# Instruction lists of the last feed-forward products, the second attention and the soft mixture of experts in another order

### What is the reference?

```python
def reference(x, ctx_1024, ...):      # x (16, 256, 256), ctx_1024 (16, 77, 256), float32
    x = x + cross_attention_0(layernorm(x), ctx_1024)         # 16 heads of 64, causal, one key and value head
    x = x + gelu(layernorm(x) @ w1 + b1) @ w2 + b2            # 256 -> 1024 -> 256
    # second attention: 16 heads of 16, 77 keys, a bias (q - k) * w_rel[head]
    q, (k, v) = layernorm(x) @ w_q, split(ctx_1024 @ w_kv)
    x = x + (softmax(q @ k.T * SCALE + bias) @ v) @ w_proj
    # soft mixture: 16 experts of 16 slots
    xn = layernorm(x, gamma, beta)
    logits = l2norm(xn) * scale @ l2norm(mu)                  # (256 tokens, 256 slots)
    dispatch, combine = softmax(logits, over tokens), softmax(logits, over slots)
    slot_in = dispatch.T @ xn
    slot_out = gelu(slot_in @ w1[e] + b1[e]) @ w2[e] + b2[e]
    return x + combine @ slot_out
```

### What does the change do?

Helpers are split so that their parts can stand apart (`outputs` by expert half, `add_x` by token half), and the lists are written anew. In the feed-forward, the last `down` products come before the queries of sequence 0. In the attention, the loop with lags becomes an explicit list on each engine: projections stand some entries behind the values that they need, the statistics of sequence 1 stand ahead of the first maxima, the queries of sequence 1 ahead of the fourth scores, and the copies of transposed probabilities go 5 to ScalarE and 3 to VectorE (4 and 4 before). Filler transposes (`stay_warm`) move: 4 at the start of the attention, 6 in the mixture, where 3 and 6 stood around the last projection. In the mixture the links of the two sequences are interleaved in another order. The rest of the diff renames arguments to fit.

```diff
@@ -976,7 +976,9 @@
     def transpose_hidden(self, pe, f, j):
         pe.wait_ge(self.rows_ready, EC * f + j + 1)
-        if j == 1:
+        if j == 0:
+            pe.wait_ge(self.xin_ready[f], 2)
+        else:
             pe.wait_ge(self.comb_ready, f + 1)
@@ -989,17 +991,16 @@
...
-    def outputs(self, pe, f):
-        for j in range(EC):
+    def outputs(self, pe, f, j):
...
@@ -1137,13 +1138,12 @@
...
-    def add_x(self, dve, f):
+    def add_x(self, dve, f, q):
...
@@ -1175,56 +1175,61 @@
     @block.tensor
     def _(pe):
         mix.logits(pe, 0)
+        stay_warm(nc, st, mix.bank_d[0], 6)
+        mix.transpose_logits(pe, 0)
         mix.transpose_x(pe, 1)
-        mix.transpose_logits(pe, 0)
+        mix.transpose_dispatch(pe, 0, 0)
         mix.logits(pe, 1)
-        mix.transpose_dispatch(pe, 0, 0)
         mix.transpose_dispatch(pe, 0, 1)
+        mix.slot_inputs(pe, 0, 0)
         mix.transpose_logits(pe, 1)
-        mix.slot_inputs(pe, 0, 0)
+        mix.slot_inputs(pe, 0, 1)
+        mix.up(pe, 0, 0)
+        mix.transpose_dispatch(pe, 1, 0)
+        mix.up(pe, 0, 1)
         mix.transpose_combine(pe, 0)
-        mix.slot_inputs(pe, 0, 1)
-        mix.transpose_dispatch(pe, 1, 0)
         mix.transpose_dispatch(pe, 1, 1)
-        mix.up(pe, 0, 0)
-        mix.up(pe, 0, 1)
+        mix.transpose_hidden(pe, 0, 0)
         mix.slot_inputs(pe, 1, 0)
-        mix.transpose_hidden(pe, 0, 0)
+        mix.transpose_combine(pe, 1)
+        mix.slot_inputs(pe, 1, 1)
+        mix.up(pe, 1, 0)
         mix.transpose_hidden(pe, 0, 1)
-        mix.slot_inputs(pe, 1, 1)
-        mix.transpose_combine(pe, 1)
         mix.down(pe, 0, 0)
-        mix.up(pe, 1, 0)
+        mix.transpose_hidden(pe, 1, 0)
         mix.up(pe, 1, 1)
         mix.down(pe, 0, 1)
-        mix.transpose_hidden(pe, 1, 0)
+        mix.outputs(pe, 0, 0)
         mix.transpose_hidden(pe, 1, 1)
-        mix.outputs(pe, 0)
         mix.down(pe, 1, 0)
+        mix.outputs(pe, 0, 1)
         mix.down(pe, 1, 1)
-        mix.outputs(pe, 1)
+        mix.outputs(pe, 1, 0)
+        mix.outputs(pe, 1, 1)
     @block.scalar
     def _(act):
         mix.scale_even(act, 0)
         mix.scale_first_odd(act)
+        mix.exponentials(act, 0, 0, (0,))
+        mix.store_x_odd(act)
         mix.square(act, 1)
-        mix.store_x_odd(act)
-        mix.exponentials(act, 0, 0)
+        mix.exponentials(act, 0, 0, (1,))
+        mix.exponentials(act, 0, 1, (0,))
         mix.scale_even(act, 1)
-        mix.exponentials(act, 0, 1)
-        mix.exponentials(act, 1, 0)
         mix.store_inputs_act(act, 0, 0)
+        mix.exponentials(act, 0, 1, (1,))
+        mix.exponentials(act, 1, 0, (0,))
+        mix.store_inputs_act(act, 0, 1)
+        mix.store_hidden(act, 0, 0)
+        mix.exponentials(act, 1, 0, (1,))
         mix.exponentials(act, 1, 1, (0,))
-        mix.store_inputs_act(act, 0, 1)
         mix.exponentials(act, 1, 1, (1,))
-        mix.store_hidden(act, 0, 0)
         mix.store_hidden(act, 0, 1)
         nc.scalar.activation(st.spare[:, 2:3], st.half[:, 0:1], ACT.Gelu)
         mix.gelu(act, 0, 0)
+        mix.store_hidden(act, 1, 0)
         mix.gelu(act, 0, 1)
-        mix.store_hidden(act, 1, 0)
         mix.store_hidden(act, 1, 1)
         mix.gelu(act, 1, 0)
         mix.gelu(act, 1, 1)
     def _(dve):
         mix.centre(dve, 1)
         mix.affine(dve, 1)
-        mix.store_x_even(dve)
         mix.maxima_over_tokens(dve, 0, 0)
         mix.maxima_over_tokens(dve, 0, 1)
+        mix.store_x_even(dve)
         mix.maxima_over_slots(dve, 0)
+        mix.store_dispatch(dve, 0, 0)
+        mix.invert(dve, 0, 0)
         mix.scale_odd(dve, 1)
-        mix.store_dispatch(dve, 0, 0)
         mix.store_dispatch(dve, 0, 1)
-        mix.invert(dve, 0, 0)
         mix.maxima_over_tokens(dve, 1, 0)
         mix.maxima_over_tokens(dve, 1, 1)
         mix.maxima_over_slots(dve, 1)
-        mix.invert(dve, 0, 1)
-        mix.store_combine(dve, 0)
         mix.store_dispatch(dve, 1, 0)
         mix.store_dispatch(dve, 1, 1)
+        mix.store_combine(dve, 0)
+        mix.add_b1(dve, 0, 0)
+        mix.store_inputs_dve(dve, 1, 0)
+        mix.invert(dve, 0, 1)
         mix.invert(dve, 1, 0)
-        mix.store_inputs_dve(dve, 1, 0)
         mix.invert(dve, 1, 1)
-        mix.add_b1(dve, 0, 0)
+        mix.store_inputs_dve(dve, 1, 1)
         mix.add_b1(dve, 0, 1)
-        mix.store_inputs_dve(dve, 1, 1)
+        mix.add_b2(dve, 0, 0)
+        mix.add_b1(dve, 1, 0)
         mix.store_combine(dve, 1)
-        mix.add_b2(dve, 0, 0)
         mix.add_b2(dve, 0, 1)
-        mix.add_b1(dve, 1, 0)
         mix.add_b1(dve, 1, 1)
-        mix.add_x(dve, 0)
         mix.add_b2(dve, 1, 0)
+        mix.add_x(dve, 0, 0)
         mix.add_b2(dve, 1, 1)
-        mix.add_x(dve, 1)
+        mix.add_x(dve, 0, 1)
+        mix.add_x(dve, 1, 0)
+        mix.add_x(dve, 1, 1)
     @block.gpsimd
     def _(pool):
...
-        LAG_T, LAG_V = 3, 4
-        STEPS = ALL + LAG_V
-        NEXT_X, NEXT_Q = 2, 3
+        for engine, parts in (("act", "P0 T0 P2 T1 P5 T2 P6 P7 T3"), ("dve", "P1 P3 P4")):
...
@@ -1446,31 +1446,44 @@
...
-            for s in range(STEPS):
-                if here(s):
-                    scores(s)
-                if s == NEXT_X:
-                    nextq.transpose_x(pe, 1)
-                if s == NEXT_Q:
-                    nextq.queries(pe, 1)
-                if here(s - LAG_T):
-                    transpose_p(s - LAG_T)
-                if chunk_of(s - LAG_T) is not None:
-                    transpose_tails(chunk_of(s - LAG_T))
-                if chunk_of(s - LAG_V) is not None:
-                    weigh_values(chunk_of(s - LAG_V))
-                if chunk_of(s - LAG_V - 1) is not None:
-                    project(chunk_of(s - LAG_V - 1))
+            scores(0)
+            scores(1)
+            stay_warm(nc, st, t_bank[1], 4)
+            nextq.transpose_x(pe, 1)
+            scores(2)
+            nextq.queries(pe, 1)
+            scores(3)
+            transpose_p(0)
+            scores(4)
+            transpose_p(1)
+            scores(5)
+            transpose_tails(0)
+            transpose_p(2)
+            weigh_values(0)
+            scores(6)
+            transpose_p(3)
+            transpose_tails(1)
+            scores(7)
+            weigh_values(1)
+            project(0)
+            transpose_p(4)
+            transpose_p(5)
+            project(1)
+            pe.wait_ge(ex_ready, 2 * ALL)
             mix.transpose_b1(pe)
-            stay_warm(nc, st, t_bank[1], 3)
-            project(CHUNKS - 1)
+            transpose_tails(2)
+            transpose_p(6)
+            weigh_values(2)
+            transpose_p(7)
+            transpose_tails(3)
+            project(2)
+            weigh_values(3)
             mix.transpose_x(pe, 0)
-            stay_warm(nc, st, t_bank[1], 6)
+            project(3)
         @block.scalar
...
             nc.scalar.activation(st.spare[:, 1:2], st.half[:, 0:1], ACT.Exp)
-            for s in range(STEPS + 1):
-                if s == NEXT_Q:
-                    nextq.store_even_queries(act, 1)
-                if here(s - LAG_T) and (s - LAG_T) % 2 == 0:
-                    store_probs(s - LAG_T)
-                if chunk_of(s - LAG_T) is not None:
-                    store_tails(chunk_of(s - LAG_T))
-                if chunk_of(s - LAG_V - 1) is not None:
-                    store_heads(chunk_of(s - LAG_V - 1))
-                if here(s):
-                    for h in range(2):
-                        exponentials(s, h)
-                if s == NEXT_X - 1:
-                    nextq.store_x(act, 1)
+            nextq.store_even_queries(act, 0)
+            exponentials(0)
+            exponentials(1)
+            nextq.store_x(act, 1)
+            exponentials(2)
+            exponentials(3)
+            exponentials(4)
+            exponentials(5)
+            nextq.store_even_queries(act, 1)
+            exponentials(6)
+            exponentials(7)
+            store_probs(0)
+            exponentials(8)
+            store_tails(0)
+            exponentials(9)
+            exponentials(10)
+            store_probs(2)
+            exponentials(11)
+            store_heads(0)
+            store_tails(1)
+            exponentials(12)
+            exponentials(13)
+            store_heads(1)
+            exponentials(14)
+            exponentials(15)
+            store_probs(5)
+            store_tails(2)
+            store_probs(6)
+            store_heads(2)
+            store_probs(7)
+            store_tails(3)
+            store_heads(3)
+            mix.store_x(act)
             mix.square(act, 0)
-            mix.store_x(act)
         @block.vector
...
-            for s in range(STEPS + 1):
-                if here(s):
-                    for h in range(2):
-                        find_maxima(s, h)
-                if s == 0:
```

(150 more changed lines are left out.)

### What does the profiler show before the change?

How to read it: one execution, slowest core, us unless ns; L and a number is a source line. 1 busy time by engine, 2 the same in 40 slices (tenths; PEclk the granted TensorE clock), 3 DMA queues, 4 the chain that set the end, 5 groups by cost and what they waited for, 6 DMA issues and landing times.

```text
span 154.9 us, 3206 instructions; the slowest of 8 cores (152.1 to 154.9 us)
## 1 busy us (share of the span) xinstructions
PE 140.9 (91%) x1128; PEld 119.3 (77%) x1128; DVE 101.5 (66%) x255; ACT 90.3 (58%) x264; POOL 66.1 (43%) x128
## 2 busy tenths in 40 slices
PE   7989999999799999999999999589689789799991
PEld 7979778788779999999999999347346447589760
DVE  0686668888892918965753542786967775774752
ACT  3155787889844669313943646485987514678410
POOL 1280839887665093033296140054745722500000
PEclk9999999999987999999999999977999999999999
DMA  4799307101000270004220000299360000000022
GB/s 118 135 319 333 97 0 208 67 4 36 4 0 0 36 234 4 0 11 156 48 48 0 4 0 2 50 221 251 85 67 11 0 0 0 4 0 2 4 68 70
DMA packets 12000, 10.45 MB, mean 67 GB/s; under 512 B 5792, under 2 KB 10536, under 8 KB 11856
## 3 DMA queue, kind: packets, MB, share of 16 engines
q1 hardware_dynamic: 11408, 9.84, 24.0%
q10 hardware_dynamic: 576, 0.41, 0.9%
HBM read 9.37 MB, written 0.52 MB: 64 GB/s over the span
## 4 chain that ended last, share of the span: by engine, by line
PE 60%; POOL 13%; DVE 9%; issue 5%; DMA 5%; ACT 4%; ACTq 1%; DVEq 0%; POOLq 0%
PE att_p_bank L541 8%; PE ffn_o_bank L1784 6%; POOL att_prob L803 5%; DMA early_w_raw<-in_wkv 5%; PE ffn_h_bank L1764 4%; PE att_o_bank L1443 3%; PE att_s_bank L963 2%; POOL att_tails L804 2%; PE att_t_bank L1404 2%; PE att_o_bank L1636 2%; ACT att_ex L1478 2%; PE att_s_bank L1393 2%; POOL all_rstd L261 1%; DVE all_stats L247 1%; DVE all_xn L268 1%
## 5 line engine op out<-in xcount | busy, mean ns | idle before, releaser
L1478 ACT ACTIVATE att_ex<-att_s_bank,att_mx 128x77 f32<-128x77 f32 x64 | 14.7, 366 | 3.4 <-DVE att_mx L1526 3.4
L256 POOL TENSOR_SCALAR all_var_eps<-all_mean_var 128x2 f32<-128x2 f32 x8 | 2.0, 256 | 31.3 <-DVE all_mean_var L251 31.3
L1596 POOL TENSOR_TENSOR att_prob<-att_ex,att_rinv 128x256 f32<-128x256 f32 x16 | 9.9, 616 | 8.7 <-DVE att_rinv L1538 8.7
L803 POOL TENSOR_TENSOR att_prob<-att_ex,att_rinv 128x256 f32<-128x256 f32 x16 | 10.2, 638 | 7.3 <-DVE att_rinv L706 7.3
L1828 ACT ACTIVATE ffn_h_bank<-ffn_h_bank,all_ffn_b 128x256 f32<-128x256 f32 x16 | 6.5, 448 | 5.8 <-PE ffn_h_bank L1764 5.8
L1867 DVE TENSOR_TENSOR ffn_hT_lo<-ffn_h_bank,ffn_hT_hi 128x512 fp32r<-128x512 f32 x8 | 5.5, 684 | 6.7 <-ACT ffn_hT_hi L1832 6.6
L541 PE MATMUL att_p_bank<-att_wo_hi,att_oT_hi 128*128 128x256 f32 x32 | 9.7, 302 | 0.0
L1784 PE MATMUL ffn_o_bank<-ffn_w_w_hi,ffn_hT_hi 128*128 128x256 f32 x32 | 9.3, 290 | 0.2 <-DVE all_mu_unit L1854 0.2
L1764 PE MATMUL ffn_h_bank<-all_xT_hi,ffn_w_w_hi 128*128 128x256 f32 x32 | 9.4, 293 | 0.0
L541 PE MATMUL att_p_bank<-att_wo_lo,att_oT_hi 128*128 128x256 f32 x32 | 9.3, 290 | 0.0
L541 PE MATMUL att_p_bank<-att_wo_hi,att_oT_lo 128*128 128x256 f32 x32 | 9.3, 290 | 0.0
(11 more groups left out here) (333 smaller groups left out, 486.1 us busy)
## 6 DMA issues: line engine op xcount, KB each, us to landing
all_raw<-in_L_ffn_w SPq DMA_DIRECT2D x3, 1024.0 KB, 6.6
all_raw<-in_wo SPq DMA_DIRECT2D x1, 1024.0 KB, 9.6
all_raw<-in_L_ffn_w SPq DMA_DIRECT2D x2, 512.0 KB
all_raw<-in_wq SPq DMA_DIRECT2D x3, 256.0 KB, 9.3
all_x<-in_x SPq DMA_DIRECT2D x2, 256.0 KB, 4.2
all_xn<-in_L_xattn_w_kv SPq DMA_DIRECT2D x1, 512.0 KB, 7.2
out<-moe_y SPq DMA_DIRECT2D x4, 128.0 KB, 1.9
all_raw<-in_wq SPq DMA_DIRECT2D x2, 128.0 KB, 8.1
```

Of the source, the lines that this page charges most:

```text
L803: nc.gpsimd.tensor_tensor(main, e[:, :, 0:MAIN], w.to_broadcast([P, B * NC, MAIN]), ALU.mult).then_inc(p_ready, 1)
L1478: last = nc.scalar.activation(ex[n % RING][:, r, :], s_bank[n % BANKS][:, r * SK:(r + 1) * SK], ACT.Exp, bias=mx[n % BANKS][:, r:r + 1])
L1596: nc.gpsimd.tensor_tensor(main, e[:, :, 0:MAIN].rearrange("p (i h) k -> p i h k", i=2), w.to_broadcast([P, 4, MAIN]).rearrange("p (i h) k ...
```

### What were the times without the change?

| what | value |
|---|---|
| time, median of 3 runs | 157.04 us (156.58 to 158.65) |
| the profiled execution: its time, its span on the slowest core | 156.69 us, 154.9 us |
| spans of the 8 cores | 152.1 to 154.9 us |
| mean granted clock of the cores | 0.976 (core 0, the slowest) to 1.000 |
| busy share on core 0 | PE 91%, PEld 77%, DVE 66%, ACT 58%, POOL 43% |
| core 0, 100 to 104 and 104 to 108 us: granted clock | 0.87, 0.70 |
| core 0, 108 to 112 us: ACT busy | 3.97 of 4.00 us |
| stages on core 0 | feed-forward to 97.5 us, second attention to 129.7 us, mixture to the end |

### Faster or slower?

The changed kernel takes 150.98 us (median of 4 runs, 149.91 to 152.96) against 157.05 us before: ratio 0.96, 95% interval 0.951 to 0.969. The gain of 6.1 us is half as large again as the 4.0 us forecast. The run of 152.96 us, the one with the profile, was disturbed on core 7 and is left out of the ratio; the other three took 149.91 to 151.56 us.

What follows compares the result with a forecast made beforehand. No engine is full from 97 us on; the chain hops between engines, so only waits can go. 157.04 - 2.5 - 1.2 - 0.8 = 152.5 us, made 153.0 for overlap and PE gaps that only move; range 150.6 to 156.2 us.

Steps and rivals of the forecast that it cites:

- The start of the attention: Second attention's start: second sequence's rows about 1.5 us sooner, its queries near 1.9 us at full clock; 2.5 us saved.
- The end of the attention: Last exponential to last projection, 8.8 us: later projections hide head copies, input transposes precede the last one; about 1.2 us.
- the danger: ScalarE, nearly full at 108 to 112 us, gets another copy; late waits draw a clock drop: 158.0 us; slower 0.04.
- the mixture: Mixture: 0.44 us of logit transposes move ahead, products fill the 0.5 us output bias wait; about 0.8 us saved.
- The discount for overlap: On the whole sum: overlapping gains and PE gaps that only move make 153.0 us likeliest instead of 152.5.

### Why was the prediction right in direction and too small?

The main cause: TensorE, ScalarE and VectorE wait less for one another at three places of the second attention. At full clock it fell from 30.95 to 26.51 us from first scores to residual sum, 4.4 us. On core 5, 1.65 us of this lie before the seventh group of exponentials, 1.02 between there and the last exponential, and 1.78 behind it. With the waits went most of a drop of TensorE's clock that had struck five of eight cores (granted clock 0.87 and 0.70 on core 0 from 100 to 108 us); filling one wait of the old kernel with transposes, which ended the drop, was worth 2.0 us to the slowest core. The end of the feed-forward gave another 0.35 us, and the mixture's new order nothing (18.79 to 18.91 us). The sum, 157.05 - 4.4 - 2.0 - 0.35 + 0.12, is 150.4 us; 150.98 was measured, and in two of the four runs one core still lost clock.

- **The start of the attention, put at 2.5 us, was right in mechanism and about right in size.** The prediction had the second sequence's rows and queries come earlier and the queries run at full clock. With the old start put back the changed kernel took 153.59 us, 2.6 more than its 150.98. The earlier rows and queries are 1.25 us of the attention on cores at full clock (27.76 against 26.51 us), and the end of the feed-forward another 0.35; on the five cores where the clock dropped the attention took another 1.2 to 1.6. On those the clock is close to half of it. At full clock the queries took about 1.9 us in the old kernel too. The Trainium skill, page "TensorE: Matmul & The Clock Gate", part 1, says that the throttled state is the default and that activity releases it. The traces agree: in the old kernel twelve filler transposes in a wait of 1.9 us, which do no work for the result, brought all cores of the profiled run to a clock of 0.997 or more and the time from 156.76 to 154.72 us. Whether the four fillers or the order keeps the clock up in the changed kernel was not tried apart.
- **The end of the attention, put at 1.2 us, was right in mechanism and too small.** The prediction had each copy of heads hidden behind transposes, so that the projections need not wait for it. The time from the last exponential to the residual sum fell by 1.8 us (8.78 to 7.0). Two entries in ScalarE's list are needed for it: with the copies of two heads moved back behind the last exponentials and tails, and TensorE's list untouched, the attention took 2.2 us more and the kernel 152.63 us. The prediction named the new places of the projections; what mattered as much was that the copy which feeds each projection came early. Whether early copies would have done as much in the old list was not tried.
- **The failed step: the middle was left out, and one more copy for ScalarE was named as the danger.** The middle gained 1.02 us. In the old kernel ScalarE waited 0.45, 0.53 and 0.92 us in front of copies whose transposes were not done, with exponentials behind them in its list. These were ready during the whole of the first wait and part of the second; in the third, their maxima came only about 0.1 us before its end, because TensorE too was late with the scores, after 0.74 us of waiting for a copy of heads. The fifth probability copy, the one with the 0.92 us, went to VectorE, and ScalarE got two that come after the last exponentials. With the old split put back in the changed kernel, where the scores come early, ScalarE waited 0.93 us in front of this copy and the attention took 1.25 us more (151.92 us for the kernel). How many copies an engine has mattered less than whether the wait in front of one stands ahead of critical work. The moved projection ahead of the scores was not tried by itself.
- **The failed step: the mixture, put at 0.8 us, gave minus 0.1.** The prediction counted 0.44 us of logit transposes moved ahead of a wait and 0.5 us of waiting for the output bias filled. The first came true and was lost again at once. In the new order TensorE transposes the dispatch weights ahead of the logits of sequence 1, and has to wait for ScalarE's exponentials (core 5):

```profile
127.56 0.44 PE L917 MATMUL att_s_bank<-all_consts,moe_xa 128*128 128x128 f32 x2 [1.05 <-DVE moe_xa L1080]
127.83 0.38 PE L917 MATMUL att_o_bank<-all_consts,moe_xa 128*128 128x128 f32 x2
128.49 0.44 PE L946 MATMUL att_t_bank<-all_consts,moe_ex 128*128 128x128 f32 x2 [0.28 <-ACT moe_ex L1039]
```

  From the first input transposes to the next group of another kind pass 0.93 us (0.49 before). The second was read too large: the 0.5 us are VectorE's sum, and during most of them TensorE was still busy with another product; its rows before, core 5, leave 0.12 us of idle time (147.08 to 147.20 us). And TensorE's stretch, from the input transposes to the start of the last product, grew from 17.22 to 17.64 us. With the old lists back in the changed kernel it was 17.22 again, the stage 18.49 us and the kernel 149.65 us, so the interleaving costs 0.42 us of the stage. PE rows of the new order, core 5, show one place (start us, duration; what counts is the distance from a start to the next):

```profile
137.72 0.67 PE L972 MATMUL att_t_bank<-all_raw,moe_xin 128*32 128x128 f32 x16
138.32 0.33 PE L984 MATMUL att_t_bank<-all_consts,moe_hid_rows 128*128 128x128 f32 x1
138.58 0.64 PE L990 MATMUL att_o_bank<-all_raw,moe_hid 128*32 128x256 f32 x8
139.15 0.33 PE L984 MATMUL att_s_bank<-all_consts,moe_hid_rows 128*128 128x128 f32 x1
139.41 0.67 PE L972 MATMUL att_s_bank<-all_raw,moe_xin 128*32 128x128 f32 x16
139.87 0.64 PE L990 MATMUL att_s_bank<-all_raw,moe_hid 128*32 128x256 f32 x8
```

  The same products in the order of before, core 5:

```profile
141.96 0.64 PE L988 MATMUL att_o_bank<-all_raw,moe_hid 128*32 128x256 f32 x8
142.42 0.66 PE L972 MATMUL att_t_bank<-all_raw,moe_xin 128*32 128x128 f32 x16
142.86 0.67 PE L972 MATMUL att_s_bank<-all_raw,moe_xin 128*32 128x128 f32 x16
143.29 0.67 PE L988 MATMUL att_s_bank<-all_raw,moe_hid 128*32 128x256 f32 x8
```

  A group of 128x32 products holds TensorE for 0.43 to 0.46 us if another such group follows and for 0.57 to 0.60 us if a 128x128 transpose or product follows; a lone transpose between two takes 0.26 us, where two in a row took 0.11 us each. The new order has 7 runs of 128x32 groups, the old one 3. By these rows 4 more changes of kind, each 0.14 us on the narrow group and 0.10 to 0.15 us on its neighbour, are about 1 us, an estimate; the waits that the new order did fill, 0.31 us ahead of the logit transposes of sequence 1 and 0.12 us ahead of the last outputs, are less. That change of kind is the price, rather than waits inside the groups, was read from the rows and not tried by itself. The Trainium skill, page "TensorEngine Tiling (Array Packing)", section "Key Properties", says that a change of the tiling mode, not only of the tile, drains TensorE. The rows agree, with about 0.14 us on the group that is left. The stage did not grow by the whole 0.42 us, since its last two sums end about 0.3 us closer behind the last products than in the old kernel, with the old lists as well; why was not tried.
- **The discount for overlap was wrong.** The prediction took 0.5 us off its sum for gains that only move. Put back one by one, the three parts of the attention cost 1.25, 2.20 and 1.25 us, 4.70 together, against 4.4 for all: they nearly add. In part this is chance, since the three together are not the old list: the first probability copy and the projection ahead of the last scores stayed where the change has them.

The new order has one weak place. The transpose of the expert bias, which waits for all expert loads, now stands ahead of the last third of the attention. In the profiled run core 7 waited there.

```profile
PE att_s_bank L906 <- DMA all_beta<-in_L_ffn_ln_beta: 2.3, 1, 2.3
```

That row is of the waits of core 7 (total us, times, longest); its stretches (span, then busy PE, PEld, DVE, ACT and POOL, then the granted clock) follow:

```profile
116.00:120.00 4.00, 2.65 (x17) 1.59 (x18) 3.32 (x10) 0.96 (x2) 2.14 (x5) 0.78 0.08 10
120.00:124.00 4.00, 4.00 (x25) 2.90 (x24) 0.00 (x0) 1.33 (x4) 0.00 (x0) 0.79 0.00 0
```

The clock is at 0.78 and 0.79 there. Its attention took 30.00 us in place of 26.51. This is the danger that the prediction named, a wait at the end that draws a clock drop, on one core. A later place for this transpose was not tried.

### What carries over to other kernels?

Where several engines hand work round in fixed lists, look for an entry that waits while ready work stands behind it, and move that entry (a copy, a statistic, a projection) rather than count the load of each engine: here two copies put late again cost the new list 2.2 us. Look also at the idle time that such a wait leaves on TensorE, since the clock that is lost there can cost as much as the wait, and on eight cores the slowest one sets the time. Before interleaving two chains on TensorE to fill its waits, count the changes between kinds of product that this makes.

### What did the runs show of the hardware that was not expected?

- The clock drop differs from core to core within one run of one program: in the old kernel three cores took 30.95 us for the attention and five 31.8 to 33.7 us, with the same lists. Twelve transposes of about 0.11 us each, in a wait that they did not even fill (0.41 us of it were left on core 5), ended it on all cores of the profiled run.
- At full clock the stages repeat to 0.04 us across cores and runs (26.49 to 26.53 us for the attention in two kernels), so that a stage cut at two events shows effects of 0.1 us which the whole time hides.
- A group of 128x32 products on TensorE holds it some 0.14 us longer when a 128x128 one follows than when its own kind does (0.57 to 0.60 us and 0.43 to 0.46 us).
